# Layer 0 cross-attention: scores taken a second time in transposed form, softmax normalised behind the values product

### What is the reference?

```python
Q = (tgt @ wq + bq).reshape(B, T, N_HEADS, HEAD_DIM).transpose(0, 2, 1, 3)     # T = 100
K = (memory @ wk + bk).reshape(B, S, N_HEADS, HEAD_DIM).transpose(0, 2, 1, 3)  # S = 361
V = (memory @ wv + bv).reshape(B, S, N_HEADS, HEAD_DIM).transpose(0, 2, 1, 3)
scores = jnp.einsum('bhtd,bhsd->bhts', Q, K) * scale
attn = jax.nn.softmax(scores, axis=-1)
ctx = jnp.einsum('bhts,bhsd->bhtd', attn, V)
ctx = ctx.transpose(0, 2, 1, 3).reshape(B, T, D_MODEL)
attn_out = ctx @ wo + bo
x = _layer_norm(tgt + attn_out, g1, be1)
...
```

### Which lines change?

Layer 0's attention is rewritten. For each tile the scores are taken in the old orientation (tokens on partitions, called A below) only for their row maxima. They run one tile ahead. The negated maxima are split into three bfloat16 parts that together hold the float32 value, transposed by one small matmul, spread by a mask (NMB), and put into PSUM by a bfloat16 matmul with ones as the start of a second score product, in the other orientation (context rows on partitions, called B). ScalarE's exponential then writes what the values product reads, with no transposes of probabilities. B is done in six halves a tile (three chunks of context rows, two 32-row blocks of TensorE's rows in each), in banks 4 and 5; each half is put out together with one A half of the next tile, which uses the other two 32-row blocks. The values carry 16 columns of ones behind each head's 16 columns, so that the product also gives the exponentials' sums. The product is copied out, transposed to tokens on partitions (four transposes), divided by the sums (one instruction), and transposed back (two) for the output projection. GpSimd's masked copies of Q are as before. The diff, cut: of the lines taken out, nearly all are left out, as the functions above show them.

```diff
--- before.py
+++ after.py
...
+        def wk(off, n):
+            return WORK[:, off:off + n]
...
+        E0T = [ar(A_QB + 800, QUAD, N4), wk(0, 1600).rearrange("p (r n) -> p r n", r=QUAD),
+               wk(1600, 1600).rearrange("p (r n) -> p r n", r=QUAD)]
+        CSB, ATN = ar(A_QB + 2400, N4), ar(A_QB + 2800, D)
+        NMB = AR[:, A_PT:A_PT + 200].bitcast(BF16)
+        N3 = AR[:, A_PT + 200:A_PT + 264].bitcast(BF16)
+        ONB = AR[:, A_PT + 264:A_PT + 328].bitcast(BF16)
+        IDB = AR[:, A_PT + 328:A_PT + 392].bitcast(BF16)
+        NRES, CRC = ar(A_PT + 392, H), ar(A_PT + 408, H)
...
-                nc.gpsimd.memset(VP[i], 0.0).then_inc(sem("vp_zeroed"), 1)
-            nc.gpsimd.memset(WORK[0:TQ, 0:8 * PADK], 0.0).then_inc(sem("pb_zeroed"), 1)
+                nc.gpsimd.memset(VP[i], 1.0).then_inc(sem("vp_filled"), 1)
+            nc.gpsimd.memset(N3, 0.0).then_inc(sem("n3_zeroed"), 1)
+            nc.gpsimd.memset(ONB, 1.0).then_inc(sem("onb_ready"), 1)
...
+                    pool.wait_ge(sem(f"s_done{l}"), (6 if l == 0 else 3) * (b - 1))
...
-                nc.gpsimd.memset(VP[i], 0.0).then_inc(sem("vp_zeroed"), 1)
+                nc.gpsimd.memset(VP[i], 0.0).then_inc(sem("vp_filled"), 1)
...
+                act.wait_ge(sem("at_done0" if l == 0 else "pv_done1"), b + 1 if l == 0 else 3 * (b + 1))
+                src = PS[:, 7, 0:KD * TQ] if l == 0 else PS[:, 4:6, 0:TQ]
...
-            act.wait_ge(sem("pb_zeroed"), 1)
+            def exp0(b, h):
+                k, rp = h // 2, 1 - h % 2
+                kn = KCH[k][1]
+                act.wait_ge(sem("s_done0"), 6 * b + h + 1)
+                nc.scalar.activation(E0T[k][0:kn, 2 * rp:2 * rp + 2, :], PS[0:kn, 4:6, 0:N4],
+                                     ACT.Exp).then_inc(sem("exp_done"), 1)
+            def c_evac(b):
+                act.wait_ge(sem("pv_done0"), 3 * (b + 1))
+                nc.scalar.activation(CSB, PS[:, 6, 0:N4], ACT.Identity).then_inc(sem("c_evac0"), 1)
+            def attn0(b, par, first, last, k_next):
+                if not first:
+                    c_evac(b - 1)
+                exp0(b, 0)
+                if not last:
+                    k_evac(0, b + 1, 1 - par, 1)
+                exp0(b, 1)
+                exp0(b, 2)
+                if not first:
+                    o_evac(0, b - 1, 1 - par)
+                exp0(b, 3)
+                exp0(b, 4)
+                exp0(b, 5)
+                if k_next:
+                    k_evac(0, b + 2, par, 0)
+            k_evac(0, 1, 1, 0)
+            attn0(0, 0, True, False, True)
+            with act.Fori(0, 6) as r:
                 for h in range(2):
+                    attn0(2 * r + h + 1, 1 - h, False, False, True)
+            attn0(13, 1, False, False, True)
+            attn0(14, 0, False, False, False)
+            attn0(15, 1, False, True, False)
+            c_evac(NT - 1)
...
+            def v_evac0(b, par, c, bank, o=0, wait_c=0):
                 kn = KCH[c][1]
+                dve.wait_ge(sem("v_done0"), 3 * b + max(c, wait_c) + 1)
+                ps = PS[0:kn, bank, o:o + D].rearrange("p (h d) -> p h d", d=HD)
+                bv = BC[0][0:kn].rearrange("p (h d) -> p h d", d=HD)
+                v = VP[par][0:kn, c].rearrange("p j n -> p (j n)").rearrange("p (h x) -> p h x", x=2 * HD)
+                nc.vector.tensor_tensor(v[:, :, 0:HD], ps, bv, ALU.add).then_inc(sem("v_evac0"), 1)
...
+            def a_max(t, a):
+                n = 8 * t + a
+                dve.wait_ge(sem("a_done0"), n + 1)
+                nc.vector.tensor_reduce(NMX4[0:TQ, 2 * (a % 2):2 * (a % 2) + 2, a // 2],
+                                        PS[0:TQ, 2 * (a % 2):2 * (a % 2) + 2, 0:NK],
+                                        axis=AX.X, op=ALU.max, negate=True).then_inc(sem("mx_done"), 1)
+            def max_parts(t, ch):
+                dve.wait_ge(sem("mx_done"), 8 * (t + 1))
+                p0, p1, p2 = (N3V[0:TQ, :, i:12:3] for i in range(3))
+                res = NRES[0:TQ].rearrange("p (r s) -> p r s", r=QUAD)
+                ch(nc.vector.tensor_copy(p0, NMX4[0:TQ]))
+                ch(nc.vector.tensor_tensor(res, NMX4[0:TQ], p0, ALU.subtract))
+                ch(nc.vector.tensor_copy(p1, res))
+                nc.vector.tensor_tensor(p2, res, p1, ALU.subtract).then_inc(sem("parts_done"), 1)
+            def max_rows(b):
+                dve.wait_ge(sem("nmt_done"), b + 1)
+                nc.vector.tensor_tensor(NMB.rearrange("p (s t) -> p s t", s=QUAD),
+                                        PS[:, 7, 0:TQ].unsqueeze(1).to_broadcast([P, QUAD, TQ]),
+                                        CST[:, C_MASK + 2:C_MASK + 6].unsqueeze(2).to_broadcast([P, QUAD, TQ]),
+                                        ALU.mult).then_inc(sem("nm_ready"), 1)
+            def c_norm(b, ch):
+                dve.wait_ge(sem("ctr_done0"), b + 1)
+                v = PS[0:TQ, 6, :].rearrange("p (h x) -> p h x", x=2 * HD)
+                ch(nc.vector.reciprocal(CRC[0:TQ], v[:, :, HD]))
+                nc.vector.tensor_tensor(ATN[0:TQ].rearrange("p (h d) -> p h d", d=HD), v[:, :, 0:HD],
+                                        CRC[0:TQ].unsqueeze(2).to_broadcast([TQ, H, HD]), ALU.mult).then_inc(
+                    sem("norm_done0"), 1)
...
+                if not last:
+                    a_max(b + 1, 0)
+                max_rows(b)
+                if not last:
+                    a_max(b + 1, 1)
+                    a_max(b + 1, 2)
+                if not first:
+                    c_norm(b - 1, ch)
+                if not last:
+                    a_max(b + 1, 3)
+                    v_evac0(b + 1, 1 - par, 0, 7, 0, 1)
+                    v_evac0(b + 1, 1 - par, 1, 7, D, 1)
+                    a_max(b + 1, 4)
+                    a_max(b + 1, 5)
+                if not first:
+                    wo_add0(b - 1, 1 - par)
+                if not last:
+                    a_max(b + 1, 6)
+                    v_evac0(b + 1, 1 - par, 2, 7)
+                    a_max(b + 1, 7)
+                    max_parts(b + 1, ch)
+            NMX4 = NMX.rearrange("p (r s) -> p r s", r=QUAD)
+            N3V = N3.rearrange("p (r x) -> p r x", r=QUAD)
+            nc.vector.tensor_copy(IDB, IDN).then_inc(sem("idb_ready"), 1)
+            dve.wait_ge(sem("n3_zeroed"), 1)
+            for a in range(8):
+                a_max(0, a)
+            max_parts(0, ch0)
             attn0(0, 0, True, False, ch0)
+            with dve.Fori(0, 6) as r:
+                ch0.begin(r * 8 + 6)
                 for h in range(2):
                     attn0(2 * r + h + 1, 1 - h, False, False, ch0)
+                assert ch0.n == 8
+            ch0.begin(6 + 8 * 6)
+            attn0(13, 1, False, False, ch0)
+            attn0(14, 0, False, False, ch0)
+            attn0(15, 1, False, True, ch0)
+            c_norm(NT - 1, ch0)
...
+                o = D if l == 0 and bank is None and c == 1 else 0
+                ps = PS[0:kn, bank or (7 if l == 0 else 6 + c % 2), o:o + D]
...
+            def a_half(t, a, wait=True):
+                n = 8 * t + a
+                if a == 0:
+                    pe.wait_ge(sem("qb_done0"), 2 * t + 1)
+                    pe.wait_ge(sem("k_evac0"), 2 * t + 1)
+                if a == 4:
+                    pe.wait_ge(sem("qb_done0"), 2 * t + 2)
+                    pe.wait_ge(sem("k_evac0"), 2 * t + 2)
+                if wait:
+                    pe.wait_ge(sem("mx_done"), n - 1)
+            def a_head(par, a, i):
+                r, c, j = 2 * (a % 2) + i, a // 4, a // 2 % 2
+                rows = slice(32 * r, 32 * r + 32)
+                ins = mm(PS[0:TQ, r, 0:NK], QB[par][rows, c, j, :], KT[par][rows, c, :], start=True, stop=True)
+                if i:
+                    ins.then_inc(sem("a_done0"), 1)
+            def b_half(b, par, h, first):
+                if h == 0:
+                    pe.wait_ge(sem("nm_ready"), b + 1)
+                if h or not first:
+                    pe.wait_ge(sem("exp_done"), 6 * b + h)
+                k0, kn = KCH[h // 2]
                 for i in range(2):
+                    r = 2 * (1 - h % 2) + i
+                    rows = slice(32 * r, 32 * r + 32)
+                    mm(PS[0:kn, 4 + i, 0:N4], ONB[rows, 0:kn], NMB[rows], start=True, stop=False)
+            def b_head(par, h, c, i):
+                k0, kn = KCH[h // 2]
+                r = 2 * (1 - h % 2) + i
+                rows = slice(32 * r, 32 * r + 32)
+                ins = mm(PS[0:kn, 4 + i, c * 2 * TQ:(c + 1) * 2 * TQ], KT[par][rows, c, k0:k0 + kn],
+                         QB[par][rows, c].rearrange("p j t -> p (j t)"), start=False, stop=(c == KD - 1))
+                if c and i:
+                    ins.then_inc(sem("s_done0"), 1)
+            def s_round(b, par, h, first, last):
+                if not last:
+                    a_half(b + 1, h + 2)
+                b_half(b, par, h, first)
+                for i in range(2):
```

(168 more changed lines are left out.)

11 lines of the change are left out of this document (removed).

### Where does the old version spend its time?

One profiled execution on the slowest core, in us unless ns is written; L12 is line 12 of the kernel. 1 busy time (PEld: TensorE's weight loads), 2 busy tenths in 40 slices (PEclk: granted clock), 3 DMA queues, 4 the chain that ended last, 5 costly groups with the idle time before them and its releaser, 6 DMA issues.

```text
span 1721.4 us, 27079 instructions
## 1 busy us (share of the span) xinstructions
PE 1455.1 (85%) x9110; PEld 894.5 (52%) x9111; DVE 974.3 (57%) x2085; ACT 603.2 (35%) x1477; POOL 464.6 (27%) x338
## 2 busy tenths in 40 slices
PE   5999999999699389999999678899898344999980
PEld 3566666666466345555555345555555232666650
DVE  3566666666865710000000269999999677555546
ACT  2566666666121022222222133333333102343430
POOL 2000000000100111111111115566566405555540
PEclk9899999999899589999999889999999655999995
DMA  8000000000300700000000350000000230222226
GB/s 281 17 18 17 9 17 17 17 9 1 118 10 20 266 25 24 24 21 24 21 24 21 106 183 19 17 17 26 17 17 0 75 113 16 79 79 78 77 68 190
DMA packets 62534, 93.86 MB, mean 55 GB/s; under 512 B 6689, under 2 KB 43497, under 8 KB 62497
## 3 DMA queue, kind: packets, MB, share of 16 engines
q1 hardware_dynamic: 53184, 67.94, 12.3%
q0 software_dynamic: 9312, 25.44, 4.8%
HBM read 75.72 MB, written 17.63 MB: 54 GB/s over the span
## 4 chain that ended last, share of the span: by engine, by line
PE 69%; DVE 14%; issue 7%; ACT 3%; DMA 2%; POOL 2%; SPq 2%; DVEq 0%; ACTq 0%; POOLq 0%
PE PS L1398 7%; PE PS L1410 7%; PE PS L1559 6%; PE PS L1439 6%; PE PS L1250 6%; PE PS L1240 6%; PE PS L1264 5%; PE PS L1190 4%; DVE head_max L1065 3%; PE PS L1340 3%; PE PS L1488 3%; PE PS L1180 3%; DVE work L1043 2%; PE PS L1331 2%; SPq L192 2%
## 5 line engine op out<-in xcount | busy, mean ns | idle before, releaser
L420 POOL TENSOR_TENSOR arena<-arena,head_sum 121x1600 f32<-121x1600 f32 (+1 forms) x48 | 171.4, 3570 | 147.2 <-DVE head_sum L1049 147.2
L770 DVE TENSOR_REDUCE neg_max<-PS 100x2 f32<-100x722 f32 x128 | 116.1, 908 | 130.6 <-PE PS L1240 130.5
L350 POOL DMA_INDIRECT work<-tokens,token_of_row x97 | 94.2, 971 | 271.0 <-PE PS L1385 258.2
L978 DVE TENSOR_TENSOR work<-work,PS 128x512 f32<-128x512 f32 x32 | 22.0, 687 | 234.5 <-PE PS L1410 234.5
L526 ACT ACTIVATE work<-PS,neg_max 100x361 f32<-100x361 f32 x256 | 140.7, 560 | 2.0 <-DVE neg_max L770 2.0
L341 POOL TENSOR_TENSOR arena<-arena,consts 128x200 f32<-128x200 f32 x64 | 45.9, 737 | 342.1 <-PE PS L1240 335.3
L357 POOL DMA_INDIRECT pairs_y<-work,pair_of_row x97 | 95.8, 987 | 143.9 <-ACT work L579 143.0
L1398 PE MATMUL PS<-arena,work 128*128 x516 | 130.5, 385 | 0.0
L1250 PEld LDWEIGHTS PS<-consts,work 100*121 100x121 f32 x768 | 92.5, 187 | 69.4 <-issue 49.8
L508 ACT ACTIVATE arena<-PS 121x600 f32<-121x600 f32 x128 | 85.9, 671 | 121.0 <-PE PS L1250 121.0
L1559 PE MATMUL PS<-arena,work 128*128 x260 | 124.0, 599 | 0.0
(11 more groups left out here) (203 smaller groups left out, 2522.1 us busy)
## 6 DMA issues: line engine op xcount, KB each, us to landing
arena<-in_L_ffn_w SPq DMA_DIRECT2D x40, 512.0 KB, 8.9
arena<-in_ctx_t SPq DMA_DIRECT2D x32, 361.0 KB, 3.0
arena<-in_L_ffn_wg SPq DMA_DIRECT2D x8, 1024.0 KB, 8.3
arena<-pairs_y SPq DMA_DIRECT2D x8, 800.0 KB
arena<-in_L_ffn_w SPq DMA_DIRECT2D x16, 256.0 KB, 9.1
tokens<-arena SPq DMA_DIRECT2D x8, 400.0 KB
work<-pairs_y SPq DMA_DIRECT2D x16, 200.0 KB
arena<-in_L_xattn_w SPq DMA_DIRECT2D x2, 1024.0 KB, 11.7
```

Of the source, the lines that this page charges most:

```text
L420: nc.gpsimd.tensor_tensor(e, e, r.to_broadcast([kn, H, TQ]), ALU.mult).then_inc(sem("p_done1"), 1)
```

### How long did it take before?

| what | value |
|---|---|
| busy over the whole span: PE, PEld, DVE, ACT, POOL | 1455.1, 894.5, 974.3, 603.2, 464.6 us |
| 200 to 300 us (inside layer 0's attention): PE, DVE, ACT, POOL | 99.94, 67.54, 63.36, 4.00 us of 100, granted clock 1.00 |
| L770, DVE maxima of a pair of heads | x128, 116.1 us, 908 ns each |
| L753, DVE division of one head's exponentials | x256, 92.8 us, 405 ns each |
| L526, ACT exponentials of one head | x256, 140.7 us, 560 ns each, and 206 ns for its sum |
| L508, ACT move of transposed pieces out of PSUM | x128, 85.9 us, 671 ns each |
| L1250, L1240, L1264, PE transposes, scores, values | 114.2, 110.4, 91.9 us |

### Did it help?

Faster: a run takes 4.4% less time than it did.

The changed kernel takes 1652.42 us (median of 4 runs, 1641.84 to 1654.51) against 1725.35 us beside it: ratio 0.9563, 95% interval 0.9519 to 0.9607. The profiled execution took 1654.51 us.

A forecast was written before the change was run, and what follows sets the result against it. TensorE was taken to bound layer 0's attention: scores 6.8, A pair 0.9, values 2.8, transposes 1.0, projections 6.9, waits 0.8 make 19.2 us a tile against 24.0. Sixteen tiles save 77, about 9 given back: 1726 - 68 = 1658 us, range 1632 to 1694.

The forecast's parts named there:

- TensorE is the bound: Layer 0's attention: TensorE bounds the stage, busy 99.94 us from 200 to 300 us, against VectorE 67.54 and ScalarE 63.36.
- Transposes of probabilities removed: Layer 0's attention tile: eight groups of transposes go, 5.7 us a tile; seven small ones stay, about 1 us.
- The second scores are nearly free: Layer 0's attention: a combined A and B half takes 1.05 to 1.2 us; six are 6.8 us a tile.
- the strongest rival of the forecast: Layer 0's attention: A and B don't overlap, halves cost 1.9 us, tile some 25, kernel 1750 us; chance of slower 0.05.
- Values at 2.8 us a tile instead of 5.1: Layer 0's values product: four column blocks take turns as in layer 1; three chunks take 2.8 us instead of 5.1.
- Waits of 0.8 us a tile: TensorE's waits in a layer 0 attention tile: about 0.8 us, with little of the exponentials' wait showing.
- the rounds with the A pair ahead: Layer 0's score work a tile: six combined halves at 6.8 us and the A pair ahead at 0.9 us.
- projections: TensorE's projections in a layer 0 attention tile: 6.9 us of the 19.2 us forecast.
- What is given back: Layer 0's attention: the first tile's A, paced by eight maxima, and the parts behind it give back about 9 us.
- the saving of the tiles: Layer 0's attention: sixteen tiles save 16 x 4.8 = 77 us.

### Why was the prediction right?

The kernel before took 1725.35 us and the changed one 1652.42 us (ratio 0.9563, interval 0.9519 to 0.9607), where 1658 us had been forecast. The main cause: TensorE's stream of instructions sets the time of a tile in layer 0's attention, before and after, and the change made that stream 5.4 us shorter a tile (24.0 to 18.62 us), by these parts: transposes 4.7 us less, values 2.6 us less, scores 0.5 us more although they are taken twice, waits 1.4 us more. Scores and values come out so low because matmuls on different 32-row or 32-column blocks of the array run at once: with the two score products of a round put into the same row blocks a round took 1.68 us instead of 0.99, and with the values product's column blocks no longer in turns a third of it took 1.93 us instead of 0.82.

**TensorE is the bound: right.** It was argued from its 99.94 us busy of 100. With 48 transposes a tile of constant data put back into the changed kernel, which no engine waited for, a tile took 23.10 us and the kernel 1717.7 us: they cost 4.48 us of the 5.0 us that their own length gives (48 of 104 ns where nothing waits), and the rest fell into a wait. Most of the 5.4 us that the change took off a tile is thus TensorE's own time in transposes, and hand-offs between engines can't have been much of the old tile.

**Transposes of probabilities removed, 5.7 us a tile, and 1 us of small ones added: right.** The small ones took 0.15, 0.53 and 0.32 us.

**The second scores are nearly free: right, and the most important step.** A round is one half of the scores for the row maxima (A) and one half of the second, transposed scores (B). The forecast put it at 1.05 to 1.2 us, from layer 1, where 12 instructions of 200 columns in four row blocks take 0.87 us. It took 0.99 us. With the B half moved into the same two row blocks as A, and nothing else changed, a round took 1.68 us, a tile 22.78 us and the kernel 1722.58 us, 0.9973 of the kernel before. So the score product is doubled and yet all score work grew only from 6.2 to 6.7 us a tile; where the two halves share row blocks, practically the whole gain of the change is gone. This was also the strongest rival of the forecast (no overlap, halves of 1.9 us, 1750 us in all). It named the right danger and priced it too high: the round without overlap between A and B is 1.68 us, as two heads of A, and two of B, still run side by side. The Trainium skill, page "TensorE: Matmul & The Clock Gate", section "Part 3: Packing small matmuls — row/col tiling", says that matmuls in different row groups of 32 run at once; the 0.99 against 1.68 us agrees.

**Values at 2.8 us a tile instead of 5.1: right, and a little better, 2.5 us.** The 2.8 are three times layer 1's busy time of 0.93 us, which holds the modelled end of the last matmul; by starts a chunk (one of three parts of a tile's values) took 0.82 us. With the products ordered so that four in a row use the same column block, a chunk took 1.93 us instead of 0.82, a tile 2.5 us more and the kernel 1699.66 us (one run). The order of the products alone, not their number or the longer runs without a wait, makes the difference.

**Waits of 0.8 us a tile: too low, 1.7 us.** TensorE waited 0.90 us for ScalarE to copy K out of the one bank of the projections, and 0.78 us for the spread maxima, which VectorE makes only after a 0.91 us maximum of the next tile, first in its order. The forecast hadn't followed VectorE's order; no run changed that order to show what it gives back. The exponentials over one pair of banks didn't show: from 100 to 300 us TensorE's matmuls waited for none of them. In sum a tile took 18.62 us for 19.2 forecast: the rounds with the A pair ahead were overpriced by 1.0 us, values by 0.3 and projections by 0.2, and the waits underpriced by 0.9.

**What is given back: underpriced at the start, and one item at the end not foreseen.** The forecast took 16 tiles of 4.8 us, 77 us, less 9 given back, 68 in all. A tile saved 5.4 us, which makes 86, and 71 us were measured from the first scores to the feed-forward (403.2 to 331.9 us), so 15 were given back. Two items are known. The first tile's A, paced by its maxima, took 12.2 us until the first B half (45.1 to 57.3 us), not 9. It ran at half clock from about 49 us on, but so did the kernel before in its first tile (0.50 from 48 to 58 us). In the traced execution the last tile ran at half clock from 336 us on, after TensorE had waited 1.71 us for the parts of its maxima, with no A beside its B. With A products of no use put beside the last tile's B, which cut that wait too, the granted clock stayed at 1.00, the feed-forward began 10.2 us earlier and the kernel took 1644.27 us: more work in less time. With the transposes of constant data put back, the same wait of 1.71 us stood and the clock held too, so the added matmuls and not the shorter wait are what the two runs share. Chance isn't ruled out: of four executions of the changed kernel one took 1641.84 us at a mean granted clock of 0.916, the others some 1653 us at 0.910 or 0.911, so the fall at the end seems to have stayed away once without any added work. The balance 86 - 12 - 10 = 64 us falls 7 us short of the 71; that remainder lies in the first and last tiles, which have fewer projections, and was not taken apart.

That the total came within 6 us of the forecast is partly luck: the saving of the tiles was 9 us too small in the forecast and the amount given back 6 us too small, and the two errors work against each other. The mechanism, TensorE's stream and what runs at once in it, was right.

### What carries over to other kernels?

A product with 32 rows or 32 columns of the array costs by what runs beside it. Before adding or removing such work, look which 32-row or 32-column blocks neighbouring instructions use, and let them take turns: here that choice was worth 70 us for the scores and, in one run, 47 us for the values, with no instruction added or removed. Doubling a small product to get it in the orientation that the next one reads can then be cheaper than transposing its result. When a stage with a pipelined partner ends, look at the granted clock of its last piece.

### What did the runs show of the hardware?

- Four column blocks at once: 32 float32 instructions of 100 columns, 121 rows deep, took 0.82 us in turns and 1.93 us block by block, a factor of 2.35. Row blocks behaved alike: four A heads on four row blocks took 0.80 us, as long as two heads on two blocks before (0.78 us).
- In the traced execution of the changed kernel, as likely in two others of its four, the granted clock fell from 1.00 to 0.50 (2.4 to 1.2 GHz) at the last tile, behind a wait of 1.71 us, and stayed there to the attention's end, though TensorE was busy for 9.06 of the 10 us from 340 us on. A wait of 1.71 us doesn't by itself bring it down: with 48 transposes a tile added the same wait stood and the clock was 1.00 until 420 us, past the last B half. With more score matmuls and the wait cut to 0.23 us it was 1.00 until 350 us. The Trainium skill, page "TensorE: Matmul & The Clock Gate", section "Part 1: The HAM clock gate (the "warmup" mystery)", has the slow clock as the default that activity releases. The two runs with more matmuls agree; the last tile of the changed kernel doesn't, as its 9.06 busy us of 10 did not bring the clock back.
- VectorE's first split of the maxima, 16 columns to bfloat16, took 0.43 to 0.45 us in the fourteen tiles where GpSimd made masked Q copies beside it, and 0.19 us in the first and the last tile, where GpSimd had none. The Trainium skill, page "SBUF — State Buffer", section "Who interferes with whom", has casts among the VectorE instructions that can enter a mode in which they contend with GpSimd for a shared port pair, held by one of the two for a whole instruction; the durations fit, but no run took GpSimd's work away to show it.

```profile
54.78 0.19 DVE L765 CAST arena<-neg_max 100x16 bf16<-100x16 f32 x1
...
203.74 1.00 POOL L346 TENSOR_TENSOR arena<-arena,consts 128x200 f32<-128x200 f32 x2 [17.59 <-PE PS L1313]
204.34 0.43 DVE L765 CAST arena<-neg_max 100x16 bf16<-100x16 f32 x1
...
334.15 0.19 DVE L765 CAST arena<-neg_max 100x16 bf16<-100x16 f32 x1
```

The fence is the changed kernel's timeline: the 0.43 us end at 204.77, with GpSimd's 204.74.
